# Adjacency rows loaded in chunks of 1024 columns instead of 2048

### What does this kernel compute?

```python
def _L0_gnn_ref(x, adj, W, b):
    adj_hat = adj + jnp.eye(adj.shape[0], dtype=adj.dtype)
    d = 1.0 / jnp.sqrt(adj_hat.sum(axis=1))
    norm_adj = d[:, None] * adj_hat * d[None, :]
    h = norm_adj @ x
    return h @ W.T + b
h = jnp.maximum(_layernorm(x, axis=-1), 0.0)      # x is (8192, 256), float32
x = x + _L0_gnn_ref(h, adj, L0_gnn_W, L0_gnn_b)   # adj is (8192, 8192), float32, 256 MB
return x
```

### What does the change do?

A row tile comes in eight chunks of 1024 columns (512 KB, 4 KB a partition), in twelve slots: the slots hold 6 MB as before. Chunks still alternate between VectorE and ScalarE. The places in which other work stands among the chunks of a tile (behind the second or the fourth) become the fourth and the eighth, the same columns. The last row tile ends in chunks of 1024, 640 and 384 columns as before, the ones before it are 1024 anyway.

```diff
-CHUNK = 2048
-LAST_PIECES = [(CHUNK // 2, CHUNK // 2), (CHUNK // 2, CHUNK * 5 // 16, CHUNK * 3 // 16)]
+CHUNK = 1024
+LAST_PIECES = [(CHUNK,), (CHUNK * 5 // 8, CHUNK * 3 // 8)]
...
-CHUNK_SLOTS = 6
+CHUNK_SLOTS = 12
...
-                if n != FIRST_CHUNK[tile] + 3:
+                if n != FIRST_CHUNK[tile] + 7:
...
             for tile in range(FT):
                 chunks = list(range(len(WIDTHS[tile])))
-                sum_chunks(tile, chunks[:2])
+                sum_chunks(tile, chunks[:4])
...
-                sum_chunks(tile, chunks[2:])
+                sum_chunks(tile, chunks[4:])
```

### What does the profiler show before the change?

How to read it: one execution, slowest core, us unless ns; L and a number is a source line. 1 busy time by engine, 2 the same in 40 slices (tenths; PEclk the granted TensorE clock), 3 DMA queues, 4 the chain that set the end, 5 groups by cost and what they waited for, 6 DMA issues and landing times.

```text
span 841.3 us, 2989 instructions; the slowest of 8 cores (838.7 to 841.3 us)
## 1 busy us (share of the span) xinstructions
PE 357.2 (42%) x618; PEld 155.8 (19%) x618; DVE 336.7 (40%) x477; ACT 258.7 (31%) x296; POOL 320.8 (38%) x403
## 2 busy tenths in 40 slices
PE   0253253333324322524334343435343345798646
PEld 0121021111111100101111111112111112333435
DVE  3334234234244333444334433334443344443545
ACT  1323223322332232233223333323332234433432
POOL 5544554542634375475642244134223422220000
PEclk9966756666766867757866786666667666799967
DMA  8999999999999999999999999999999999999994
GB/s 258 342 339 333 339 336 339 337 334 338 344 331 340 333 336 341 326 344 337 339 328 342 340 340 338 333 333 337 337 337 337 342 335 335 333 337 340 336 339 168
DMA packets 39332, 278.34 MB, mean 331 GB/s; under 512 B 4369, under 2 KB 4754, under 8 KB 5778
## 3 DMA queue, kind: packets, MB, share of 16 engines
q1 hardware_dynamic: 39314, 278.15, 98.2%
HBM read 277.09 MB, written 1.05 MB: 331 GB/s over the span
## 4 chain that ended last, share of the span: by engine, by line
DMA 85%; ACT 5%; issue 5%; POOL 2%; DVE 2%; PE 1%; SPq 0%; POOLq 0%; DVEq 0%
DMA chunk<-adj_rows 85%; ACT chunk L348 5%; DVE parts L413 1%; POOL lane_sums L312 1%; POOL lane_sums L311 1%; PE banks L534 1%; SPq L239 0%; POOL h_own L296 0%; POOL root L336 0%; DVE newton_row L419 0%; POOL rstd L270 0%; DVE stats L400 0%; POOLq L84 0%; DVE scale L434 0%; DVE newton_row L421 0%
## 5 line engine op out<-in xcount | busy, mean ns | idle before, releaser
L475 PE MATMUL banks<-t_tiles,dh 128*128 128x512 f32 x416 | 293.1, 870 | 453.3 <-ACT dh L380 453.3
L413 DVE TENSOR_REDUCE parts<-chunk 128x1 f32<-128x2048 f32 (+1 forms) x114 | 256.4, 2249 | 257.5 <-DMA chunk<-adj_rows 257.3
L348 ACT ACTIVATE chunk<-chunk 128x2048 f32<-128x2048 f32 (+1 forms) x113 | 213.7, 1891 | 440.2 <-DMA chunk<-adj_rows 440.2
L475 PEld LDWEIGHTS banks<-t_tiles,dh 128*128 128x128 f32 x416 | 114.4, 289 | 630.6 <-issue 620.6
L336 POOL TENSOR_TENSOR root<-total,minus_half 128x1 f32<-128x1 f32 x56 | 31.0, 554 | 327.3 <-DVE total L458 327.0
L458 DVE TENSOR_REDUCE total<-parts 128x1 f32<-128x5 f32 (+1 forms) x56 | 8.9, 158 | 157.6 <-ACT chunk L348 157.5
L311 POOL TENSOR_TENSOR lane_sums<-lane_sums,t_tiles 128x1024 f32<-128x1024 f32 x28 | 65.6, 2342 | 4.5 <-DMA t_tiles<-adj_cols 4.0
L312 POOL TENSOR_TENSOR lane_sums<-lane_sums,t_tiles 128x1024 f32<-128x1024 f32 x28 | 65.6, 2344 | 2.2
L296 POOL TENSOR_SCALAR x_ring<-x_ring,meanvar 128x256 f32<-128x256 f32 x56 | 63.7, 1146 | 2.9
L291 POOL TENSOR_SCALAR var_eps<-meanvar 128x2 f32<-128x2 f32 x32 | 7.3, 228 | 149.8 <-DVE meanvar L404 149.6
L380 ACT ACTIVATE dh<-x_ring,scale 128x256 f32<-128x256 f32 x52 | 26.4, 508 | 121.9 <-DVE scale L434 121.9
(11 more groups left out here) (47 smaller groups left out, 110.8 us busy)
## 6 DMA issues: line engine op xcount, KB each, us to landing
chunk<-adj_rows SPq DMA_DIRECT2D x222, 1024.0 KB, 19.6
t_tiles<-adj_cols SPq DMA_DIRECT2D x28, 1024.0 KB, 20.0
x_ring<-x_rows SPq DMA_DIRECT2D x7, 1024.0 KB, 22.7
t_own<-adj_cols SPq DMA_DIRECT2D x4, 1024.0 KB, 22.1
chunk<-adj_rows SPq DMA_DIRECT2D x3, 512.0 KB, 15.5
x_own<-x_rows SPq DMA_DIRECT2D x1, 1024.0 KB, 25.5
out_rows<-x_own SPq DMA_DIRECT2D x3, 256.0 KB, 2.3
chunk<-adj_rows SPq DMA_DIRECT2D x1, 320.0 KB, 16.0
```

The source lines that it names most:

```text
L348: nc.scalar.activation(rows, rows, ACT.Copy, accum_out=parts[:, tile, i:i + 1]).then_inc(act_summed, 1)
L413: nc.vector.tensor_reduce(parts[:, tile, i:i + 1], chunk_of(n), AX, ALU.add).then_inc(dve_summed, 1)
L475: last = nc.tensor.matmul(m_ps[:, IH * f + k, :], features[:, P * f:P * f + P], t_of(tile)[:, BANK * k:BANK * k + BANK], start=start, stop ...
```

### How fast was the old version?

| | |
|---|---|
| time, median of 3 runs | 842.18 us (840.92 to 843.0) |
| profiled execution: time / span of its slowest core | 843.42 us / 841.3 us |
| spans of the eight cores | 838.7 to 841.3 us |
| data moved by the core shown, mean rate | 278.34 MB, 331 GB/s |
| busy: TensorE / VectorE / ScalarE / GpSimd | 42% / 40% / 31% / 38% |
| chain that ended last | DMA 85%, ACT 5%, issue 5%, POOL 2%, DVE 2%, PE 1% |
| waits of SyncE before chunk loads (L239), for VectorE / for ScalarE | 462.6 us in 109 waits / 244.5 us in 104 waits |
| from issue to landing, 1 MB chunk | 19.6 us median |
| issue of one chunk load by SyncE | 0.33 us median |

### What was predicted before the run?

The prediction took the DMA transfers to bound the kernel, with memory setting their rate. It added 2 us for the extra packets to 842.2 us, giving 844 us, with a range of 836 to 860.

### What happened to the run time?

New time over old: 1.0264, so slower.

| | before | after |
|---|---|---|
| time, median of 4 runs each | 842.59 us | 864.39 us |
| ratio, 95% interval | | 1.0264 (1.0248 to 1.0281) |
| spans of the eight cores | 838.7 to 841.3 us | 859.1 to 862.0 us |

What follows compares the result with a forecast made beforehand.

Steps and rivals of the forecast that it cites:

- The transfers bound the kernel: Whole span: the one hardware queue has its 16 engines in packets 98.2% of the time, moving 278.15 MB whatever the chunk.
- The 222 or so added sums never reach the end: VectorE gains about 20 us of work, ScalarE 40 to 50; both idle over 250 us, so none reaches the end.
- The tail stays: Last tile: it ends in the same pieces of 1024, 640 and 384 columns on the same engines, so no change.
- Each nanosecond that does not halve with the packet costs 2 us: Chunk loads: 31,800 more packets on 16 engines make each fixed nanosecond per packet cost 2 us of span.
- Memory, not packets, sets the rate, so one nanosecond is left over: Chunk streaming: memory sets the rate, leaving one nanosecond or so per packet, which adds 2 us to 842.2.
- The evidence for that step: Tail of the kernel before: 290 GB/s at share 0.99, but 328 at 0.94 and 240 at 0.63, read as memory-bound.
- The signals of the added transfers: Chunk loads: some 3,500 more small signal packets, counted with the data packets at one nanosecond or so each.
- The other side, that shorter chunks even out the engines and free slots sooner: Chunk streaming: the rate rises by 0.7%, giving 836 us; a faster kernel was given chance 0.17.

### Why was the prediction wrong?

The prediction was 844 us, with a range of 836 to 860; 864.39 was measured, 21.8 us slower than before. **The main cause: chunks of 1024 columns come in packets of 4 KB instead of 8 KB, and with eight cores sharing memory each extra packet costs its engine 10 to 11 ns.** With the packets alone made 4 KB (1 MB transfers, sums and slots as before) the kernel took 863.48 us against 844.34, a loss of 19.1 us where the whole change lost 21.8. With 2 KB packets it took 897.05. Doubling the transfers alone cost 4.6 us, and both together 21.3.

- *The transfers bound the kernel.* Right. The engines are in packets for 98% of the span before and 97% after, and the loss is a steady fall from 337 to 329 GB/s.
- *The 222 or so added sums never reach the end.* Right. VectorE's sums took 16 us longer and ScalarE's, with the accumulator reads, 43 us, near the 20 and 40 to 50 forecast. With the loads changed alone, and the sums left at 2048 columns, the ratio was 1.0253, within the interval of the whole change, 1.0248 to 1.0281.
- *The tail stays.* Right: 10.3 us before and 9.7 after, from the last activation of a chunk to the end.
- *Each nanosecond that does not halve with the packet costs 2 us.* Right as arithmetic, (28,000 + 3,500) / 16 ns. By it, the 21.8 us are 11 ns a packet.
- *Memory, not packets, sets the rate, so one nanosecond is left over.* This is the step that failed. Its first half is true: a single core ran in 682.35 us where eight take 837.05. The "so" is not. The term was put at 1 ns a packet, 2 us in all, and measured 10.8 ns. Beside idle neighbours the split into 4 KB packets cost 5.1 us; under contention, where it was expected to hide, it cost 19.1. A stream held back by its neighbours' traffic is not free of a price for its packets.
- *The evidence for that step.* It was read from windows of 2 and 4 us in the tail, taken to be a flow of 4 KB and smaller pieces; the rates for a full share came out at 349 and 381 GB/s. There the other cores were finishing too: core 0 of the same execution was down to a share of 0.48.

```profile
826.00:828.00 2.00, 2.00 (x6) 1.57 (x5) 0.74 (x2) 1.66 (x2) 0.00 (x0) 0.50 0.48 177
```

  A core whose neighbours are idle goes faster whatever its packets are (422 GB/s alone). The windows mixed two effects that work against each other. The one at full share, 290 GB/s, pointed the right way but overstates it, as 4 KB packets run at about 329 in steady flow; and it is no pure flow of 4 KB, since 57 of its 227 data packets are of 8 KB by the trace's packet records.
- *The signals of the added transfers* were counted with the rest at a nanosecond or so. With the transfers alone doubled (512 KB, packets of 8 KB) the kernel took 848.93 us, 4.6 us more, 21 ns a transfer; the packets of their signals are recorded at 9 ns, which is 2.0 us of it.
- *The other side, that shorter chunks even out the engines and free slots sooner,* did not show: the steady rate fell, and with the loads split but the sums and the six slots left alone the loss was the same. SyncE did wait only 323 us for slots instead of 707, but it spent 607 us in its issues instead of 102.

What stays open: why a packet's price is partly hidden alone and paid in full, at 4 KB, beside seven others. The records show that packets overlap alone (a share of 100.3%) and, with packets of 2 KB, also on eight cores (a share of 1.01 in steady windows), but not what limits that under contention. Nor was it tried how many neighbours it takes, whether they share memory or only the way to it, or whether packets above 8 KB would gain.

### What carries over to other kernels?

When a kernel streams at the limit of memory, count its packets. What sets them is the run of bytes that is contiguous on both sides, and not the size of the transfer or of the buffer. Here 8 KB to 4 KB cost 2.3% and 8 KB to 2 KB 6.2%, while halving the transfer at the same packet cost 0.6%. And to price a small packet from a trace, take steady stretches in which all cores stream, never the tail, where the neighbours are letting go of memory.

### What did the runs show of the hardware?

- The median hold of an engine by a packet is linear in its size with eight cores: 309, 159 and 84 ns for 8, 4 and 2 KB. This is 9 ns and 75 ns for each 2 KB, and the signal packets take 9 ns as well.
- Alone, an extra 4 KB packet cost 2.9 ns by the time of the kernel and about 4.4 ns by the steady rate (422 to 417 GB/s, an estimate); with eight cores it cost 10.8 ns by the time.
- The issue of a load can become slow: the median issue of a chunk load took 0.33 us before, 0.37 with 4 KB packets in 1 MB transfers, 0.58 with 8 KB packets in 512 KB transfers, 1.04 in the kernel after. With 2 KB packets it took 3.1 us (L247, min/median/max ns). What an issue waits for in that time, these runs do not show.

```profile
L247 SPq DMA_DIRECT2D chunk<-adj_rows x227: 398/3122/9177, 2.0 to 871.2; - x114
```

  SyncE does nothing else in this kernel, so it cost nothing that stands out: the price of a packet was no higher there (9.9 ns) than with issues of 0.37 us (10.8 ns). Loads issued by an engine that also computes were not tried.
